# Adding up the experts' results: four contiguous steps instead of one strided sum, some of them on POOL

**Trace summary.** How to read it: one execution, slowest core, us unless ns; L and a number is a source line. 1 busy time by engine, 2 the same in 40 slices (tenths; PEclk the granted TensorE clock), 3 DMA queues, 4 the chain that set the end, 5 groups by cost and what they waited for, 6 DMA issues and landing times.

```text
span 1799.0 us, 24889 instructions
## 1 busy us (share of the span) xinstructions
PE 1401.7 (78%) x9070; PEld 883.3 (49%) x9070; DVE 1105.0 (61%) x2226; ACT 829.6 (46%) x1218; POOL 565.7 (31%) x665
## 2 busy tenths in 40 slices
PE   5477836766899995788888887788788878799970
PEld 4233523433678773444444354334344354699960
DVE  7678787766533545576767245566767325355787
ACT  2476436563433421256666522465456621266550
POOL 6577155555111030010101000010056004766640
PEclk9599967887889997589999996688899978899985
DMA  2690000002201010000000000000022242567854
GB/s 81 234 322 1 1 0 1 1 24 79 83 34 50 27 37 3 1 1 1 1 2 1 1 1 0 1 1 1 1 78 98 119 160 73 191 202 211 270 198 172
DMA packets 69069, 124.23 MB, mean 69 GB/s; under 512 B 7318, under 2 KB 55126, under 8 KB 67928
## 3 DMA queue, kind: packets, MB, share of 16 engines
q1 hardware_dynamic: 56664, 85.92, 14.6%
q0 software_dynamic: 12288, 36.72, 5.5%
HBM read 60.22 MB, written 62.39 MB: 68 GB/s over the span
## 4 chain that ended last, share of the span: by engine, by line
PE 56%; DVE 25%; ACT 7%; POOL 6%; issue 4%; DMA 1%; POOLq 0%; SPq 0%; DVEq 0%; ACTq 0%
PE psum L1839 10%; PE psum L1713 8%; DVE neg_max L2363 6%; PE psum L2012 5%; PE psum L1812 5%; PE psum L1773 5%; DVE probs L2381 5%; PE psum L1919 4%; ACT probs L2124 3%; PE psum L2035 3%; PE psum L305 3%; PE psum L1824 3%; PE psum L1940 2%; POOL probs L2863 2%; PE psum L1789 2%
## 5 line engine op out<-in xcount | busy, mean ns | idle before, releaser
L2124 ACT ACTIVATE probs<-psum 128x1024 f32<-128x1024 f32 (+1 forms) x480 | 435.4, 945 | 323.6 <-PE psum L1824 161.5
L2363 DVE TENSOR_REDUCE neg_max<-psum 128x1 f32<-128x512 f32 (+3 forms) x768 | 382.0, 550 | 209.7 <-PE psum L1789 186.1
L1839 PE MATMUL psum<-probs,v 128*32 128x512 f32 (+3 forms) x2304 | 266.4, 567 | 56.6 <-POOL probs L2863 44.4
L1773 PE MATMUL psum<-kt,qt 32*128 32x512 f32 (+3 forms) x768 | 227.5, 478 | 68.6 <-DVE neg_max L2363 66.2
L1812 PE MATMUL psum<-qt,kt 32*128 32x512 f32 (+6 forms) x1152 | 246.1, 460 | 43.1 <-ACT probs L2124 25.0
L2381 DVE TENSOR_TENSOR probs<-probs 128x1024 f32<-128x1024 f32 (+1 forms) x152 | 204.5, 1402 | 40.8 <-ACT probs L2124 40.3
L1812 PEld LDWEIGHTS psum<-qt,kt 32*128 32x128 f32 (+1 forms) x1152 | 110.5, 200 | 222.4 <-issue 85.9
L310 POOL TENSOR_SCALAR q_rows<-neg_max 128x16 fp32r<-128x16 f32 x32 | 7.0, 219 | 606.1 <-DVE neg_max L2371 344.3
L1773 PEld LDWEIGHTS psum<-kt,qt 32*128 32x128 f32 x768 | 101.2, 207 | 117.8 <-DVE neg_max L2363 110.7
L2930 POOL DMA_INDIRECT results<-sp_y,sp_row x128 | 122.9, 960 | 71.0 <-ACT sp_y L2178 40.7
L2923 POOL DMA_INDIRECT many_x<-rows,where x96 | 92.5, 964 | 114.9 <-DVE where L2542 85.8
(11 more groups left out here) (296 smaller groups left out, 2525.1 us busy)
## 6 DMA issues: line engine op xcount, KB each, us to landing
many_x<-blank SPq DMA_DIRECT2D x2, 10240.0 KB, 50.1
sp_xs<-many_x SPq DMA_DIRECT2D x64, 320.0 KB, 3.6
sp_w<-in_sparse SPq DMA_DIRECT2D x8, 1280.0 KB, 10.2
x_turned<-results SPq DMA_DIRECT2D x8, 768.0 KB, 5.0
sp_back<-results SPq DMA_DIRECT2D x8, 768.0 KB, 9.0
sorted_x<-blank SPq DMA_DIRECT2D x2, 1152.0 KB, 6.5
sorted_y<-y SPq DMA_DIRECT2D x18, 128.0 KB, 1.7
rows<-in_x SPq DMA_DIRECT2D x4, 512.0 KB, 6.8
```

The costliest lines, as they stand in the source:

```text
L1773: scored_max[0] = pe.matmul(psum[:, base:base + (k1 - k0) * P], A.qt[rows, q_slot, tile * P:(tile + 1) * P], A.kt[rows, k_slot, k0 * P:k1 ...
L1839: inst = pe.matmul(psum[32 * h:32 * h + 32, bank + q0:bank + QCH], A.v[:, key, col:col + 32], A.probs[:, slot, h, at:at + QCH - q0], start ...
L2124: act.activation(dst, view, ACT.Exp if A.softmax else ACT.Square).then_inc(exped.by(A.layer, b, quad, c, step, h0), 1)
L2363: inst = dve.tensor_reduce(A.neg_max[:, g % 2, 0 if last else 1, tile, h0 + i:h0 + i + 1], bank[:, at * P:(at + cols) * P], X_AXIS, ALU.ma ...
```

**Old kernel.**

| what | us |
|---|---|
| median of three runs | 1792.27 |
| the profiled execution | 1800.77 |
| its span, first to last instruction | 1799.0 |
| gate products of rounds 48 to 63 (starts) | 1687.79 to 1741.30 |
| last indirect DMA of POOL (start) | 1755.99 |
| first tile of the second batch loaded, its sum starts | 1762.82 |
| last layer norm starts | 1791.73 |

**Computes.**

```python
scores = sigmoid(x @ gate_w)                       # 32 scores per token
topk_w, topk_i = top_k(scores, 6)                  # the best 6, made to sum to 1
routed = sum over those 6 experts e of weight_e * (silu(x @ wg[e]) * (x @ wu[e])) @ wd[e]
shared = (silu(x @ sg) * (x @ su)) @ sd
x = layernorm(x + routed + shared)
```

**Change tried.** One tile's sum is now written as four steps. With the six results of a token called 0 to 5, the first step adds 3, 4 and 5 to 0, 1 and 2 in one instruction over 768 contiguous columns; the second adds 1 to 0, the third 2 to 0, and the fourth adds `beside` and writes `x`; these three have 256 columns each. Each step waits for the one before it. The steps work in place in `back`, and `ranks` is no longer used there. Tiles 8, 10 and 12 are added on POOL, all others on VectorE as before.

The order changes too. In the loop a tile is now loaded in round 44 + 3t and added in round 46 + 3t, for tiles 0 to 5; `finish(0)` stands in round 55. The loads of tiles 6 and 7 stand after the last round, and their sums and `finish(1)` stand after the loads of tiles 8 to 15, ahead of the sums of tiles 8 to 15.

```diff
+POOL_ADDS = (8, 10, 12)
...
                 def add_back(t):
                     slot, arrived = back_at[t]
-                    done = mark(added, ml, "results", t)
+                    on_pool = t in POOL_ADDS
+                    sig = pool_added if on_pool else added
+                    for what in ("three", "two", "one", "whole"):
+                        done = mark(sig, ml, what, t)
                     if t < TILES:
                         back_ring.give(slot, done)
-                    x_ready[t // 4] = (mark(added, ml, "whole", t),)
-                    do("add_back", t=t, slot=slot, arrived=arrived)
+                    x_ready[t // 4] = (*(x_ready[t // 4] if t % 4 else ()), done)
+                    do("add_back", t=t, slot=slot, arrived=arrived, on_pool=on_pool)
...
-                    t, odd = divmod(p - FIRST_PAIRS - 5, 2)
-                    if 0 <= t < TILES and not odd:
-                        bring_back(t, landed_first)
-                    if 1 <= t <= TILES and odd:
-                        add_back(t - 1)
-                        if t % 4 == 0:
-                            finish(t // 4 - 1)
+                    t, third = divmod(p - FIRST_PAIRS - 4, 3)
+                    if 0 <= t < TILES - 2:
+                        if third == 0:
+                            bring_back(t, landed_first)
+                        elif third == 2:
+                            add_back(t)
+                            if t == 3:
+                                finish(0)
+                for t in range(TILES - 2, TILES):
+                    bring_back(t, landed_first)
                 turn_pair_hidden(PAIRS - 1)
                 pair_down(PAIRS - 2)
                 pair_down(PAIRS - 1)
...
                 for t in range(TILES, ALL_TILES):
                     bring_back(t, all_in)
-                for t in range(TILES, ALL_TILES):
+                for t in range(TILES - 2, ALL_TILES):
                     add_back(t)
                     if t % 4 == 3:
                         finish(t // 4)
...
+        def add_results(eng, q, sig, t, slot, arrived):
+
+            back = M.back[slot]
+            q.wait_ge(*arrived)
+            q.wait_ge(added, ml, "shared", t // 4)
+            q.wait_ge(scattered[1], "many", TILES * TOP_K - 1)
+            eng.tensor_tensor(back[:, 0:3, :], back[:, 0:3, :], back[:, 3:6, :], ALU.add).then_inc(sig.by(ml, "three", t), 1)
+            q.wait_ge(sig, ml, "three", t)
+            eng.tensor_tensor(back[:, 0, :], back[:, 0, :], back[:, 1, :], ALU.add).then_inc(sig.by(ml, "two", t), 1)
+            q.wait_ge(sig, ml, "two", t)
+            eng.tensor_tensor(back[:, 0, :], back[:, 0, :], back[:, 2, :], ALU.add).then_inc(sig.by(ml, "one", t), 1)
+            q.wait_ge(sig, ml, "one", t)
+            eng.tensor_tensor(x[:, t, :], back[:, 0, :], beside(t // 4)[:, t % 4, :], ALU.add
+                              ).then_inc(sig.by(ml, "whole", t), 1)
...
-            def add_back(t, slot, arrived):
-                xs = x[:, t, :]
-                q.wait_ge(*arrived)
-                q.wait_ge(added, ml, "shared", t // 4)
-                q.wait_ge(scattered[1], "many", TILES * TOP_K - 1)
-                if t >= 2:
-                    q.wait_ge(added, ml, "whole", t - 2)
-                dve.tensor_reduce(M.ranks[:, t % 2, :], M.back[slot].rearrange("p k c -> p c k"), X_AXIS, ALU.add
-                                  ).then_inc(added.by(ml, "results", t), 1)
-                q.wait_ge(added, ml, "results", t)
-                dve.tensor_tensor(xs, M.ranks[:, t % 2, :], beside(t // 4)[:, t % 4, :], ALU.add
-                                  ).then_inc(added.by(ml, "whole", t), 1)
+            def add_back(t, slot, arrived, on_pool):
+                if on_pool:
+                    return
+                add_results(dve, q, added, t, slot, arrived)
...
+            def add_back(t, slot, arrived, on_pool):
+                if on_pool:
+                    add_results(pool, q, pool_added, t, slot, arrived)
```

More of the change, by code:

```diff
@@ L2936, in _ @@
                      piece_low=piece_low, scatter=scatter, gather=gather, many_setup=many_setup,
-                     many_scatter=many_scatter, pair_down=pair_down))
+                     many_scatter=many_scatter, pair_down=pair_down, add_back=add_back))
 def rope_tables(base_freqs, angles, scale):
```

**Forecast.** TensorE bounds plain rounds, VectorE the rounds with sums and the tail. Savings of 4.9 (loop), 4.6 (its end) and 5.4 us (tail) sum to 14.9, so 1792.27 - 14.9 = 1777.4 us, range 1769 to 1786.

**Outcome.** The edit saved 0.71% of the run time.

The changed kernel took 1781.18 us (median of six runs, 1775.61 to 1783.27) against 1792.55 us for the kernel before (six runs, 1790.42 to 1795.96): a ratio of 0.9929, with an interval of 0.9912 to 0.9945, or 10 to 16 us faster. Timed a second time on another occasion the ratio was 0.9911 (0.9889 to 0.9933). The forecast was 1777.4 us, in a range of 1769 to 1786.

What follows compares the result with a forecast made beforehand.

Steps and rivals of the forecast that it cites:

- Inside the loop: Rounds of gate products 1687.79 to 1741.30: loss falls from 11.2 to 6.3 us, 4.9 us saved.
- the 2.89 us that were worked out as the bound: Sums in the loop: a tile costs TensorE time again only above 3.29 - 0.40 = 2.89 us; 2.35 expected.
- its half clock: First norm in the loop: TensorE again returns at 1.2 GHz; rival that it keeps its clock, 2.9 us less, chance 0.12.
- The base of 42.30 us: Loop: 15 rounds at 2.82 us each, without waits, would take 42.30 us instead of 53.51.
- The end of the loop: After the last rounds: second norm and sums 6 and 7 leave the loop, TensorE's 4.77 us wait goes; 4.6 us saved.
- six DMAs: End of the loop: POOL is late next, with six indirect DMAs for the last three pairs at 0.96 + 0.30 us each.
- The tail: First fetched tile to last norm: 23.5 us instead of 28.9, POOL and VectorE taking turns; 5.4 us saved.
- one pair of rows of another stage: Basis for turns in the tail: VectorE's 1024-column step beside POOL's took 2.65 us, against 1.22 extrapolated alone.
- the rival with a price on each turn: Tail: turns cost 0.3 us on each of 16 steps, 4.8 us back, 1782.2 us; chance 0.14.
- the rival without turns: Tail: POOL and VectorE do not hold each other up, 18.9 us, time 1772.8 us; chance 0.18.
- The slower one: Loop: VectorE's two-input SBUF steps wait for POOL's indirect DMAs, a tile takes 6.2 us, time 1801; chance 0.04.
- four steps take as long as a strided sum: Rival on tile cost: four contiguous steps also take 3.29 us, time some 1787 us; chance 0.05.

Runs made afterwards that it cites:

- The order alone: Against the kernel before: new order only, strided sums for all tiles, all on VectorE; ratio 0.9979 (0.9947 to 1.001), stage 4.2 us shorter.
- four steps alone: Against the kernel before: four-step sums only, all on VectorE, in the old order; ratio 0.9926 (0.9902 to 0.9949), stage 11.8 us shorter.

**Why the prediction was right.**

**Inside the loop**, 4.9 us forecast, 5.1 measured (53.51 - 48.42). The sums cost TensorE next to nothing (2.82 to 2.90 us per round), since a tile stays under the 2.89 us that were worked out as the bound; the strided sum in the new order, at 3.3 us, is over it and costs 0.87 us in the one round shown. The norm kept its half clock. The base of 42.30 us for rounds that never wait was a little high: with no wait at all they take 41.94, since the last rounds have no further pair to turn.

**The end of the loop**, 4.6 us forecast, 3.8 measured (21.53 - 17.77). This is the term that was mis-sized. That POOL is late next was right, but the prediction takes 4.6 us from six DMAs without showing how, and POOL is late by more than six: its last ten, from 1731.42 to 1743.28, follow each other with 0.30 us between. At 1.26 us each nine steps are 11.34 us; they took 11.86, as those that start during a step of VectorE's sums are longer (last section). Another 0.15 us lie behind the last DMA: from its start to the first sum it is 6.98 us, and it was 6.83. Where the remaining 0.2 us of the 0.8 come from is not shown. The order alone, whose DMAs stay short, has 17.83 us here for another reason: TensorE waits 0.79 us there at a hidden transpose behind the last gate products, and POOL 0.98 us ahead of its last six DMAs.

**The tail**, 5.4 us forecast, 5.84 measured (28.90 - 23.06). The two engines take turns, as one pair of rows of another stage had suggested. That the norm of tiles 8 to 11 starts 12.27 us after the first sum, against 12.8 worked out, is partly luck, for two errors cancel. POOL's wide step of tile 12 (1.80 us alone) comes in ahead of VectorE's last add, where the prediction had all of tile 12 beside the norm. And the turns overlap: the steps ahead of the norm, with this one, add up to 9.72 us of POOL's own time and 4.44 of VectorE's, 14.2 in all, and took 12.27. In the kernel with the first norm out of the loop, where the wide step of tile 12 does not come in, it is 10.61. So the rival with a price on each turn had the wrong sign, and the rival without turns would have ended at 18.9. The Trainium skill, SBUF — State Buffer, section "Who interferes with whom", says that a VectorE step with two SBUF inputs waits for a GpSimd step that reads SBUF and the other way round, that a reduction does not, and that a scaling from SBUF to SBUF can. All three are in the rows here: 1.53 for 0.96, 2.79 for 2.73, and 2.37 for 1.38 us.

**The other rivals.** The slower one, VectorE's steps held up by POOL's indirect DMAs, did not come: in the loop the steps kept 0.96 and 0.42 us, which also rules out that four steps take as long as a strided sum. The converse came, and the prediction had no term for it (last section).

**What to carry to other kernels.**

A step that sits between the bound engine's rounds is free up to the other engine's spare time and can cost more than its excess beyond it (here 0.87 us for 0.4 us over the bound), so its length has to be held against that slack, not against the span. Moving elementwise work to POOL bought nothing here while VectorE ran steps with two SBUF operands beside it, and about half of its worth beside a norm with its scalings (1.2 of 2.3 us); put it beside reductions or the statistics of a norm, or leave it. Where a kernel's early part wanders by more than the change is worth, compare the changed stage from a common mark in two traces.

**What the runs showed of the hardware that was not expected.**

POOL's indirect DMAs grow when they start during a VectorE step with two SBUF operands. In the timeline around the first sum above, the wide step ends at 1682.86, the DMA starts at 1682.57 with 0.29 us of that step left, and it takes 1.13 us, 0.17 more than the usual 0.96. The longest stands in the kernel with four steps alone, where a DMA starts almost together with the wide step; the third line is from the kernel with the order alone, inside the strided sum that starts at 1680.99:

```profile
1723.93 0.94 DVE L1576 TENSOR_TENSOR x_turned<-x_turned 128x768 f32<-128x768 f32 x1
1724.04 1.67 POOL L2941 DMA_INDIRECT results<-sp_y,sp_row  x1 [0.30 <-issue]
```

```profile
1681.65 0.96 POOL L2956 DMA_INDIRECT results<-sp_y,sp_row  x1 [0.59 <-ACT sp_y L2200]
```

With 0.83 us of the wide step left the DMA takes 0.71 us more. So in both cases it grows by what is left of the step, less 0.12 us; in the changed kernel the DMAs that start with 0.18 to 0.29 us of a sum's step left take 1.02 to 1.13 us. Beside the strided sum, with 2.19 us left, there is no growth. POOL waits here, VectorE does not: its wide step keeps 0.94 us. Which part of the DMA waits no run shows. The cost is small where POOL has time to spare, and it counts where POOL is itself the one that ends last, as at the end of the loop.
